# Two bias loads moved from SyncE's queue to ScalarE's in a graph network kernel

## The diff under test

The two transfers that fill `b1row` (one row of 1 KB into partition 0, and the same row into partitions 96 to 98) leave SyncE's program, where they were eighth and ninth of its loads. They become the first two instructions of ScalarE's program, ahead of its wait for CF and its first activation. Their sizes, their destination and the semaphore that they raise are as they were.

```diff
@@ block.sync
             sp.dma_start(w1T[:, :, :], w1_turned).then_inc(w1_loaded, 16)
             load_adj(1)
-            b1_rows = b1.rearrange("(a l) d -> a l d", a=1)
-            sp.dma_start(b1row[0:1, :, :], b1_rows).then_inc(b1_loaded, 16)
-            sp.dma_start(b1row[96:99, :, :], b1_rows.broadcast_to((3, LAYERS, D))).then_inc(b1_loaded, 16)
             table(CBu, cb, SMALL_B, SMALL_B + SLOTS, rankc_in)
             load_x(1)
@@ block.scalar
+            b1_rows = b1.rearrange("(a l) d -> a l d", a=1)
+            act.dma_start(b1row[0:1, :, :], b1_rows).then_inc(b1_loaded, 16)
+            act.dma_start(b1row[96:99, :, :], b1_rows.broadcast_to((3, LAYERS, D))).then_inc(b1_loaded, 16)
             act.wait_ge(order_in, 16)
 
             nc.scalar.activation(root[:, 0:1], iota[:, 0:1], ACT.Sqrt).then_inc(table_ok, 1)
```

## What the kernel has to compute

```python
# x: (64, 128, 128), adj: (64, 128, 128), about 6% of it nonzero, symmetric pattern, nonzero diagonal
def gnn(h, adj, w1, b1, w2, b2):
    for l in range(2):
        ai = jnp.einsum('bnd,od->bno', h, w1[l][:, :d])
        aj = jnp.einsum('bnd,od->bno', h, w1[l][:, d:])
        m = jax.nn.relu(ai[:, :, None, :] + aj[:, None, :, :] + b1[l])
        m = jnp.einsum('bijd,od->bijo', m, w2[l]) + b2[l]
        m = m * adj_mask[..., None]
        h = h + m.sum(axis=2)
    return h
out = layernorm(x + gnn(x, adj, w1, b1, w2, b2))      # over the last axis
```

## Baseline

| | |
|---|---|
| time, median of 3 (lowest, highest) | 113.36 us (113.19, 115.03) |
| profiled execution | 113.3 us, span of its slowest core 111.5 us |
| busy share of the span: TensorE, VectorE, GpSimd, ScalarE | 87%, 73%, 62%, 45% |
| share of the chain that ended last: TensorE, VectorE, transfers, SyncE's issues | 51%, 23%, 6%, 3% |
| mean granted clock, cores | 0.962 to 0.985 |

### One profiled run, no edit

One profiled execution on the slowest core, in us unless ns is written; L12 is line 12 of the kernel. 1 busy time (PEld: TensorE's weight loads), 2 busy tenths in 40 slices (PEclk: granted clock), 3 DMA queues, 4 the chain that ended last, 5 costly groups with the idle time before them and its releaser, 6 DMA issues.

```text
span 111.4 us, 4153 instructions; the slowest of 8 cores (109.8 to 111.5 us)
## 1 busy us (share of the span) xinstructions
PE 96.8 (87%) x1603; PEld 89.5 (80%) x1603; DVE 80.9 (73%) x293; ACT 50.6 (45%) x121; POOL 69.0 (62%) x90
## 2 busy tenths in 40 slices
PE   6798688978999989989999999998999998897600
PEld 6685477957999989979999999987999998895500
DVE  0143999998879699998479899594658558557850
ACT  4024233354377435543482777461634655447120
POOL 0008865247359749892749748998655657484382
PEclk9999999999999999999999999999999999999985
DMA  3899617100111111101111101213111101121011
GB/s 63 129 265 238 212 23 197 43 6 0 27 32 24 42 28 41 38 0 41 26 39 38 35 15 35 46 21 85 33 32 42 26 17 41 30 53 32 0 62 44
DMA packets 14502, 6.15 MB, mean 55 GB/s; under 512 B 11146, under 2 KB 13838, under 8 KB 14478
## 3 DMA queue, kind: packets, MB, share of 16 engines
q1 hardware_dynamic: 14222, 5.31, 20.3%
q0 software_dynamic: 256, 0.52, 1.5%
HBM read 3.05 MB, written 0.52 MB: 32 GB/s over the span
## 4 chain that ended last, share of the span: by engine, by line
PE 51%; DVE 23%; issue 7%; DMA 6%; POOL 4%; SPq 3%; ACT 2%; POOLq 1%; DVEq 0%
PE Z L578 17%; DVE take L925 9%; PE Z L583 6%; PE PS L554 6%; PE PS L540 5%; PE PU L522 5%; DVE mrest L954 4%; DMA CB<-in_tables_bf_dram 3%; DMA ustack<-parts 3%; SPq L359 3%; POOL out_dram L843 2%; POOL mlo L814 2%; DVE junk L888 2%; PE Z L429 2%; PE PM L598 2%
## 5 line engine op out<-in xcount | busy, mean ns | idle before, releaser
L578 PE MATMUL Z<-parts,take 128*128 128x128 bf16 x528 | 48.6, 218 | 1.8 <-DMA ustack<-parts 0.8
L814 POOL TENSOR_TENSOR mlo<-mrest 128x512 bf16<-128x512 f32 x31 | 32.0, 1040 | 14.3 <-DVE mrest L954 13.6
L578 PEld LDWEIGHTS Z<-parts,take 128*128 128x128 bf16 x528 | 38.4, 102 | 2.8 <-issue 1.9
L695 ACT ACTIVATE m<-Z 128x512 f32<-128x512 f32 (+1 forms) x48 | 26.9, 560 | 28.4 <-PE Z L583 22.9
L583 PE MATMUL Z<-ustack,CB 99*128 99x128 bf16 x165 | 36.4, 220 | 0.0
L954 DVE SCALAR_TENSOR_TENSOR mrest<-Z,m 128x512 f32<-128x512 f32 x32 | 21.8, 681 | 3.9 <-ACT m L695 3.9
L925 DVE TENSOR_TENSOR take<-rank,CB 128x112 bf16<-128x112 bf16 (+9 forms) x88 | 20.9, 300 | 0.0
L808 POOL TENSOR_TENSOR parts<-uvrest,parts 128x256 bf16<-128x256 f32 x16 | 10.8, 677 | 10.5 <-ACT parts L681 10.4
L540 PE MATMUL PS<-W,m 128*128 128x20 f32 (+1 forms) x96 | 16.4, 250 | 0.1
L583 PEld LDWEIGHTS Z<-ustack,CB 99*128 99x128 bf16 x165 | 15.9, 96 | 0.0
L540 PEld LDWEIGHTS PS<-W,m 128*128 128x128 f32 x96 | 14.7, 191 | 0.8 <-issue 0.4
(11 more groups left out here) (96 smaller groups left out, 158.0 us busy)
## 6 DMA issues: line engine op xcount, KB each, us to landing
ustack<-parts SPq DMA_DIRECT2D x90, 24.0 KB, 1.9
CB<-in_tables_bf_dram SPq DMA_DIRECT2D x3, 352.0 KB, 5.6
adj_in<-in_adj_turned_dram SPq DMA_DIRECT2D x2, 128.0 KB, 3.6
x_in<-in_x_dram SPq DMA_DIRECT2D x2, 128.0 KB, 4.6
w1T<-in_w_turned_dram SPq DMA_DIRECT2D x1, 256.0 KB, 5.0
adj_in<-in_adj_turned_dram SPq DMA_DIRECT2D x1, 256.0 KB, 4.3
x_in<-in_x_dram SPq DMA_DIRECT2D x1, 256.0 KB, 4.6
CF<-in_tables_f_dram SPq DMA_DIRECT2D x1, 187.0 KB, 5.3
```

The lines of the kernel that those rows point to most:

```text
L578: mm(o, take[:, g, 128 * t:128 * t + 128], parts[:, s, p, D:2 * D], start=(p == 0), stop=False)
L695: nc.scalar.activation(m[:, k % 2, tiles, :], Z[q][:, 0:tiles.stop - tiles.start, :], ACT.Relu).then_inc(m_ok[q], 1)
L814: P.tensor_tensor(mlo[:, k % 2, tiles, :], rest, top(rest), ALU.subtract).then_inc(mlo_ok[q], 1)
```

## Expected

One chain from CF through VectorE, TensorE and ScalarE was taken to bound the start. Of 0.7 us off SyncE and about 0.9 off GpSimd, 0 to 0.2 counts, against about 0.1 CF delay: 113.36 to 113.3 us, range 112.8 to 113.8.

## Measured

New time over old: 0.9959, so close to no change.

| | before | changed |
|---|---|---|
| median of 22 runs each, us (lowest, highest) | 113.75 (112.98, 115.73) | 113.23 (112.36, 114.69) |
| ratio, 95% interval | | 0.9959 (0.9939 to 0.9978) |
| profiled execution, span of its slowest core, us | 113.3, 111.5 | 113.9, 112.1 |

The change gains 0.41%, which is 0.0041 x 113.75 = 0.47 us (0.25 to 0.69): small, but clear of its interval. One profiled execution cannot show that in its span: the profiled one of the changed kernel was slower than that of before. So the gain is looked for in lengths inside the span, on all eight cores.

A forecast was written before the change was run, and what follows sets the result against it.

The forecast's parts named there:

- SyncE's queue is not what bounds the start: Kernel start: one chain through CF bounds it, not the transfer queue; loads behind the bias rows come 0.7 us sooner.
- The issues on ScalarE cost nothing: ScalarE at the start: two issues, 0.6 us in sum, fit its idle time between 2.02 us and 5.78 us.
- Packets of a second queue may delay CF by about 0.1 us, at worst by 1 us: CF load at the start: small packets may delay it about 0.1 us; at worst 1 us, with the kernel at 115.7 us.
- GpSimd's bias chain starts about 0.9 us sooner: GpSimd's wait for the bias rows, until 8.61 us: its seven small operations start perhaps 0.9 us sooner.
- That lead is slack, with 0 to 0.2 us of it on the chain of waits: GpSimd's parts operation ends at 14.46 us, TensorE's first Z product starts at 15.98 us; 0 to 0.2 us counts.

## Afterwards

### Why the prediction was nearly right in time and wrong in one step

The time, 113.23 us against a forecast of 113.3, lay well inside the range, and most steps hold. That the two are so near is luck: the forecast took 0.06 us off a median of three runs, 113.36 us, where the gain was 0.47 us off a median of 22 runs, 113.75 us, and the two misses of 0.4 us cancel. The cause of the gain was judged to be slack, and it is not. In what follows a ratio is a time over that of the kernel before, with its 95% interval.

- **SyncE's queue is not what bounds the start.** This holds. The first load behind the bias rows went 0.7 us sooner (4.14 instead of 4.87 us), the last two only 0.12 us. With that lead kept and GpSimd's chain made 1.4 us longer the gain was gone (ratio 1.0028, 0.9997 to 1.0059); with the lead taken away by two spare loads in the old place the ratio was 0.9971 (0.9938 to 1.0003).
- **The issues on ScalarE cost nothing.** This holds: they fit before the arrival of CF, which ScalarE awaits until 5.78 us on the slowest core both before and changed.
- **Packets of a second queue may delay CF by about 0.1 us, at worst by 1 us.** This did not show. ScalarE's first activation, which waits for CF, started at a mean over eight cores of 5.71 us before and 5.85 us changed; over the change and the three variants of it, with the second queue, the mean was 5.75 us, over the kernel before and its two variants, without it, 5.74 us. The seven means lie between 5.65 and 5.85 us, so a delay of 0.1 us is neither shown nor excluded; one of 1 us did not occur.
- **GpSimd's bias chain starts about 0.9 us sooner.** This holds: a mean of 7.22 instead of 8.21 us, 0.99 us.
- **That lead is slack, with 0 to 0.2 us of it on the chain of waits.** This is the step that failed. Its reason was that TensorE's first Z product starts 1.5 us after GpSimd's first `parts` operation ends. That compares the operation only with the engine that needs its result. It also holds up an engine that does not need it: VectorE's take steps, which are on the chain of waits (the first group from 13.63 us, the second from 14.87 us). When they overlap, the first three takes last 0.90 us instead of 0.43. The stretch from the first take to VectorE's first `mrest` operation shrank from a mean of 7.31 us to 6.69 us, by 0.62 us; with the two perm instructions ahead of the takes, beside which the operation now runs and which got 0.10 us longer, by 0.52 us. The measured gain was 0.47 us (0.25 to 0.69).

The main cause of the gain is therefore one collision less between GpSimd and VectorE, not the time of any load. It is shown from both sides: with the loads as in the kernel before and three of GpSimd's seven bias operations left out the kernel was faster by 0.6% (ratio 0.994, 0.9902 to 0.9978), with the first takes at 0.43 us on 7 of 8 cores; with the changed loads and the chain 1.4 us longer they were at 0.90 or 0.91 us on all 8 cores and nothing was gained (ratio 1.0028). Milder versions lie between: the change with the chain 0.8 us longer, ratio 1.001 (0.9977 to 1.0044), 4 of 8 cores short; one operation left out of the kernel before, ratio 0.998 (0.9947 to 1.0012), 3 of 8 cores short.

Why 0.62 us and not more: in the second take group, 16 takes, VectorE loses 4.52 - 2.34 = 2.18 us to GpSimd's second `parts` operation and what follows it, or nothing, but most of that is hidden. Where VectorE does not lose, it waits 1.97 us for TensorE's rank product right behind. Between the slowest core before and a core of the changed kernel with the common pattern (take groups of 0.43 and 2.34 us) the stretch is 0.79 us shorter, of which 0.47 us is the first group and 0.32 us the second.

What stays open is what decides the second meeting. GpSimd's second `parts` operation starts 0.60 to 0.62 us after the second take group on 53 of the 56 recorded cores of the seven kernels (on the other three it follows right behind the first); of the 8 cores before VectorE lost the meeting on 7, of the 8 changed on 2. The outcome goes with the spacing of what came before. With a first group of 0.43 us and 0.68 or 0.69 us between the starts of the two groups GpSimd lost, on 19 of 19 cores; with 0.97 us between them VectorE lost, on 8 of 8. With a first group of 0.90 us GpSimd lost on the 6 cores where its first `parts` operation began ahead of that group, and VectorE on the other 23. One of the 2 changed cores is of the 0.97 us kind, with TensorE granted 0.50 of its clock (the 1.2 GHz level) from 11 to 14 us; but three of the 8 cores of that kind had the full clock there. No experiment set that spacing, so why it decides is not shown.

### What to carry to other kernels

When an operation moves in time, look not only at who waits for its result but at what runs beside it at the old and the new place, and compare durations of equal instructions there: a group of three takes at 0.90 us on one core and 0.43 us on another was a collision that no wait row named. Look at the groups before and behind as well, as a collision that leaves one of them may reappear in the next. Slack toward the consumer is not slack toward a neighbour that the operation holds up. To tell a transfer's effect from the effect of the work that it releases, shorten or pad that work and leave the transfers alone.

### What the runs showed of the hardware that was not expected

- A long run of VectorE instructions with two SBUF operands can hold one GpSimd operation for its whole length: in the changed kernel 128 x 256 elements took 2.48 us instead of 0.67, from 13.91 to 16.39 us, and ended only after the takes (until 15.65 us) and one compare right behind them (until 15.86 us). With the roles turned, five GpSimd operations in a row (0.67 + 2.62 us) stretched the same 16 takes from 2.34 to 4.52 us in the kernel before.
- GpSimd's operations on 3 partitions collide too: in the kernel before two perm instructions took 0.90 us beside the last bias operation (3 x 256), against 0.48 us with GpSimd idle, and with the chain 1.4 us longer, a 3 x 256 bias operation took 0.76 us instead of 0.67 beside the take group that took 0.91 us.
- Two small loads issued by ScalarE ahead of its table load took 0.49 and 0.26 us of its queue and had no measurable effect on a 69 KB load (CF) issued on SyncE's queue a microsecond later: ScalarE's first activation, which waits for it, started at a mean of 5.75 us with them and 5.74 us without.
